# Another interleaving of three streams of work in a two-layer transformer kernel

**Profile.** How to read it: one execution, slowest core, us unless ns; L and a number is a source line. 1 busy time by engine, 2 the same in 40 slices (tenths; PEclk the granted TensorE clock), 3 DMA queues, 4 the chain that set the end, 5 groups by cost and what they waited for, 6 DMA issues and landing times.

```text
span 1110.5 us, 18458 instructions
## 1 busy us (share of the span) xinstructions
PE 914.2 (82%) x6280; PEld 562.6 (51%) x6280; DVE 760.6 (68%) x2756; ACT 569.6 (51%) x1450; POOL 88.6 (8%) x132
## 2 busy tenths in 40 slices
PE   2569879888989798979988898979897999896544
PEld 1335557545755565555654575546545564454111
DVE  2274766778677977788678867796779774376233
ACT  1445443866357644855295626673576434551441
POOL 0110110101001100110010000110011000000000
PEclk9758869898989899889989998989988995887556
DMA  6020020010000200020002000010002000000000
GB/s 202 0 73 1 15 63 1 1 56 23 1 6 17 63 1 6 2 77 1 1 6 72 7 1 6 16 63 1 6 9 65 1 1 6 1 1 5 1 1 5
DMA packets 12500, 24.50 MB, mean 22 GB/s; under 512 B 4413, under 2 KB 9118, under 8 KB 10870
## 3 DMA queue, kind: packets, MB, share of 16 engines
q1 hardware_dynamic: 12406, 23.31, 6.9%
HBM read 22.12 MB, written 1.18 MB: 21 GB/s over the span
## 4 chain that ended last, share of the span: by engine, by line
PE 60%; DVE 19%; ACT 11%; issue 8%; SPq 1%; DVEq 0%; POOL 0%; DMA 0%; POOLq 0%; ACTq 0%
PE ps L692 6%; PE ps L791 5%; PE ps L811 5%; PE ps L792 4%; PE ps L605 4%; PE ps L704 3%; PE ps L903 3%; PE ps L892 3%; PE ps L739 3%; PE ps L710 2%; PE ps L885 2%; PE ps L726 2%; ACT pr L1159 2%; PE ps L589 1%; DVE rank_in L1263 1%
## 5 line engine op out<-in xcount | busy, mean ns | idle before, releaser
L1063 ACT ACTIVATE probs<-sc,neg_top 128x208 f32<-128x208 f32 (+1 forms) x128 | 56.8, 444 | 134.7 <-DVE neg_top L1366 134.5
L1159 ACT ACTIVATE pr<-ps 128x512 f32<-128x512 f32 x160 | 86.5, 594 | 38.8 <-PE ps L892 35.0
L1073 ACT ACTIVATE probsT<-ps 128x384 f32<-128x384 f32 x96 | 46.9, 489 | 86.0 <-PE ps L726 84.9
L1366 DVE CUSTOM_DVE_ANT_0 sc<-ps,cst 128x208 f32<-128x208 f32 (+1 forms) x128 | 43.9, 343 | 57.1 <-PE ps L710 42.4
L1109 ACT ACTIVATE th<-ps 128x256 f32<-128x256 f32 x112 | 42.8, 382 | 74.2 <-PE ps L792 73.9
L791 PE MATMUL ps<-xfT,w 128*128 128x256 f32 x224 | 76.1, 422 | 1.8 <-DVE hid L1423 1.3
L739 PE MATMUL ps<-probsT,lat_win 80*32 80x128 f32 (+1 forms) x256 | 56.9, 308 | 20.4 <-ACT probsT L1073 20.4
L1356 DVE TENSOR_TENSOR got<-ps,rank_turn 96x512 f32<-96x512 f32 x96 | 65.3, 680 | 8.8 <-PE ps L692 8.6
L792 PE MATMUL ps<-xfT,w 128*128 128x256 f32 x224 | 68.5, 388 | 0.0
L1422 DVE SCALAR_TENSOR_TENSOR th<-th,ps 128x256 f32<-128x256 f32 x112 | 47.0, 419 | 26.2 <-ACT th L1109 24.3
L522 POOL TENSOR_TENSOR rstd<-var_e,cst 128x2 f32<-128x2 f32 x32 | 22.1, 692 | 533.8 <-DVE var_e L1251 533.8
(11 more groups left out here) (266 smaller groups left out, 2078.1 us busy)
## 6 DMA issues: line engine op xcount, KB each, us to landing
hot_low<-idx_dram SPq DMA_DIRECT2D x8, 1024.0 KB, 4.9
hot_high<-idx_dram SPq DMA_DIRECT2D x8, 512.0 KB, 6.9
hot_first<-idx_dram SPq DMA_DIRECT2D x8, 384.0 KB, 3.1
w<-in_w SPq DMA_DIRECT2D x3, 896.0 KB
xa<-in_x SPq DMA_DIRECT2D x8, 128.0 KB, 2.6
out<-fin SPq DMA_DIRECT2D x8, 128.0 KB, 1.8
cst<-in_consts SPq DMA_DIRECT2D x1, 570.0 KB
wpj<-in_wpj SPq DMA_DIRECT2D x1, 352.0 KB
```

The source lines that it names most:

```text
L1063: nc.scalar.activation(probs[:, u % 2, 0:n], sc[:, u % 2, 0:n], ACT.Exp, bias=neg_top[:, u % 2:u % 2 + 1], scale=-1.0, accum_out=total[:, ...
L1159: nc.scalar.activation(pr[:, i % PRS, :], ps[:, C0 + i % 2, :], ACT.Exp, scale=SCALE1)\
```

**Starting point.**

| what | value |
|---|---|
| time, median of 3 runs | 1116.34 us (1105.91 to 1117.71) |
| the profiled execution, own time | 1112.23 us |
| its span | 1110.5 us |
| its mean granted TensorE clock | 0.865 |
| TensorE busy | 914.2 us, 82% |
| VectorE busy | 760.6 us, 68% |
| ScalarE busy | 569.6 us, 51% |
| chain that ended last | TensorE 60%, VectorE 19%, ScalarE 11%, issue 8% |

**Reference program.**

```python
def reference(x, ...):                       # x: (8, 256, 128) float32
    # 8 heads; each query sees 96 keys: the last 64 and 32 picked by a top-k index
    x = _layernorm(x + _L0_attn_ref(x, ...))
    # 8 experts of width 176, the two best per token, and a shared one of width 352
    x = _layernorm(x + _L0_ffn_ref(x, ...))
    # a global causal attention, then a local one with a window of 32; 16 heads of 8
    x = _layernorm(x + _L1_attn_ref(x, ...))
    # gate over 8, two silu branches of width 128
    x = _layernorm(x + _L1_ffn_ref(x, ...))
    return x
```

**Change tried.** Only the letters of `ORDER` change, for TensorE (PE), ScalarE (ACT), VectorE (DVE) and GpSimd (POOL). Each string keeps its length and how often each letter stands in it: PE has 1184 letters (304 e, 584 q, 296 l), ACT 896, DVE 984, POOL 64. The strings of before and after agree in their first 100 letters on PE, 73 on ACT, 9 on DVE and 43 on POOL, and in their last 60, 53, 80 and 14. The string of SyncE (SP) is the same. The old strings repeat themselves in the middle; in the new ones the middle batches differ from each other in part. Cut to its core:

```diff
@@ -1597,43 +1597,43 @@
 ORDER = {
     "PE": (
         "eeeeeeeeqeeqqeqqqqqqqqqqqqqeqeqqqqeqqqqqqqeqeqqqqqqqeqqqqqeqqqeqqqqqqqeqeeqqqeqqeqqqqeqqqqqqqqqqqqqe"
-        "eeqqeqeeeqqqeqqeqeqqqqeeqeqqeeqqeeqqeqeeqqqeqeqqqqeeqeeeqeqqelqqlqqqqeqqqqqqeeqlqqqllqeleeqleqllelqq"
-        "lllqqlqqqqllqqqlqlqeqqlqqlqqeqeeqllleleelqqlqeqqlleeleeleelqeqqeleeqeeqleqqeeqqqleqeqqqqlqqqqqeeqqle"
-        "qlleqqeqlqqqqqqqqqeqqqeeqqlqqllqqeleeqleqlellqqqlllqqlqqqqllqqqlqlqeqlqqqlqqeqeeqllleleelqqlqeqqllee"
-        "leeleelqeqqeleeqeeqleqqeeqqqleqeqqqqlqqqqqeeqqleqlleqqeqlqqqqqqqqqeqqqeeqqlqqllqqeleeqleqlellqqqlllq"
-        "qlqqqqllqqqlqlqeqlqqqlqqeqeeqllleleelqqlqeqqlleeleeleelqeqqeleeqeeqleqqeeqqqleqeqqqqlqqqqqeeqqleqlle"
-        "qqeqlqqqqqqqqqeqqqeeqqlqqllqqeleeqleqlellqqqlllqqlqqqqllqqqlqlqeqlqqqlqqeqeeqllleleelqqlqeqqlleeleel"
-        "eelqeqqeleeqeeqleqqeeqqqleqeqqqqlqqqqqeeqqleqlleqqeqlqqqqqqqqqeqqqeeqqlqqllqqeleeqleqlellqqqlllqqlqq"
-        "qqllqqqlqlqeqlqqqlqqeqeeqllleleelqqlqeqqlleeleeleelqeqqeleeqeeqleqqeeqqqleqeqqqqlqqqqqeeqqleqlleqqeq"
-        "lqqqqqqqqqeqqqeeqqlqqllqqeleeqleqlellqqqlllqqlqqqqllqqqlqlqeqlqqqlqqeqeeqllleleelqqlqeqqlleeleeleelq"
-        "eqqeleeqeeqleqqeeqqqleqeqqqqlqqqqqeeqqleqllqqqlqqqqqqqqqqqqqqqqqqlqqllqqqlqqlqqqllqlqqqllqlqqlqqqllq"
-        "lqllqleeelelleeleleleeleleeleeleelleeleleleelellllllllllllllllllllllllllllllllllllll"
+        "qeeqqeeeeqqqeeqqqeeqqqqeeqeqqeeqqeeqqeqeqqqeeqqqqeqeqeeeqeqqelqqlqqqqeqqqqqqeelqqlqqlqeleeqleqqlellq"
+        "llqlqqqqlqlqqlqqlqleqlqqqlqqeqeeqleleelqqelqlqqleeleeleeqleeleelleqqeeqlqqqqqeeqqqqqqeqeqqqqeqqqlqlq"
+        "eqqqqelqlelqelqqqqqqqqqeqqeeqqqleleelqeleqlqqllqlqqqqllqlqqqllqqqqlqqellqllqeqeeqeeeqqqeleqqleqleqlq"
+        "qelqqqqeeleeleeleeqeleelllqqqqqqlqqqqqeqeqqelqlqeqqeqleqlelqqlqqqqqqqqqeqqeeqqqleleelqeleqlqqllqlqqq"
+        "qllqlqqqllqqqqlqqellqllqeqeeqeeeqqqeleqqleqleqlqqelqqqqeeleeleeleeqeleelllqqqqqqlqqqqqeqeqqelqlqeqqe"
+        "qleqlelqqlqqqqqqqqqeqqeeqqqleleelqeleqlqqllqlqqqqllqlqqqllqqqqlqqellqllqeqeeqeeeqqqleqqlqeeqqqeelqqq"
+        "eelqeleqeeleeleleelqqlllqqqqlqqqqqeqeqqelqlqeqqeqleqlelqqlqqqqqqqqqeqqeeqqqleleelqleqqleqllqlqqqqllq"
+        "lqqqllqqqqqqlelqlqlleqeeqeeeqqqleqqqlleelqqqleeleqeleleeleeleellqqeeqqqleqqeqqqeqqqqqleqeqleqqeqqlqq"
+        "llqqqqqqqleeeqqqqqqqqqqeeqqelelleqlqlqqllqqqlqellqlqqqlqqqqlqlelqeeqlqlqleeeqqqqqqleqqqeellqqqelqeel"
+        "qeleeleeleeleqqeelllqqqqlqqqqqeqeqqelqlqeqqeqlqllqqlqqqqqqqqqqqqqqqqqlqllqqlqqqlqqllqlqqllqlqqqlqllq"
+        "lqllqleeelelleeleeleleelleeleeleelleeleleleelellllllllllllllllllllllllllllllllllllll"
     ),
...
     "ACT": (
...
-        "qeeeeeqqqlqqqqqlqlleleqqeqqlqlqeleqeellqqeelleelleqllelllqllllqqqqlqqlqleeqlqleeeelleqlllqqeelleqllq"
-        "leelleeeeeqeqeeeeeqqqlqqqqqlqlleleqqeqqlqlqeleqeellqqeelleelleqllelllqllllqqqqlqqlqleeqlqleeeelleqll"
-        "lqqeelleqllqleelleeeeeqeqeeeeeqqqlqqqqqlqlleleqqeqqlqlqeleqeellqqeelleelleqllelllqllllqqqqlqqlqleeql"
...
+        "eeqqeeqqqqqqqqlqqqlqlellqeqeqqleqleeleqleeeelqellellqlllqllqqllllqqqqleelqlqeeleeleqqeeqeleqqelelqqe"
+        "llqeqelleelleeleeellqqqqqqqlqleqllelqqqeqqleqleeleqleeeelqellellqlllqllqqllllqqqqleelqlqeeleeleqqeeq"
+        "eleqqelelqqellqeqelleelleeleeellqqqqqqqlqleqllelqqqeqqleqleeleqleeeelqellellqlllqllqqllllqqqqleelqlq"
...
     "DVE": (
...
-        "eqeqeqeeqeeeeeeeeeeleeqeqeeqeeleeqqqeeqqqllqeqqleeqeqllqllqeqqllqellqqlqlqeqleqleqqeeeqeqqeeeqlqqleq"
-        "eqqlleqeqellellqlqqleqleqeqeqeeqeeeeeeeeeeleeqeqeeqeeleeqqqeeqqqllqeqqleeqeqllqllqeqqllqellqqlqlqeql"
-        "eqleqqeeeqeqqeeeqlqqleqeqqlleqeqellellqlqqleqleqeqeqeeqeeeeeeeeeeleeqeqeeqeeleeqqqeeqqqllqeqqleeqeql"
...
+        "lqeqleqeqeeeeeeeeeeeeeeleeqqqleqeqqeqqqeeqqqeqqqlleqlqqeellllqeqqllqeqqlleqlleqqleleeqeqqeeqeqqeeqlq"
+        "eqelqeqellelleqlqqlqeeeqeqleeqeqleeqlqqeeeeqeeqeeeeeeeqeelqqqlqqqeeqeqqlleleqeqqllllqeqqllqeqqlleqll"
+        "eqqleleeqeqqeeqeqqeeqlqeqelqeqellelleqlqqlqeeeqeqleeqeqleeqlqqeeeeqeeqeeeeeeeqeelqqqlqqqeeqeqqlleleq"
...
     "POOL": (
-        "eeeqeeleleqlelleleqlelleleqlelleleqlelleleqlelleleqlelllqlelllll"
+        "eeeqeeleleqlelleleqlelleleqlelleleqlelleleqellleelqlelllqlelllll"
```

More of the change, by code:

```diff
@@ L1611 @@
+        "llqqqqqqqleeeqqqqqqqqqqeeqqelelleqlqlqqllqqqlqellqlqqqlqqqqlqlelqeeqlqlqleeeqqqqqqleqqqeellqqqelqeel"
+        "qeleeleeleeleqqeelllqqqqlqqqqqeqeqqelqlqeqqeqlqllqqlqqqqqqqqqqqqqqqqqlqllqqlqqqlqqllqlqqllqlqqqlqllq"
+        "lqllqleeelelleeleeleleelleeleeleelleeleleleelellllllllllllllllllllllllllllllllllllll"
     ),
     "ACT": (
-        "eeeeeeeeeeeqeeqqqqqqeeqqqeeqeqeqqqeqeeqqqeqqeqqeeqqeeqeeqeqqeqqqqqqqeeqeeeeqeqeeeqqeqqeeqeqeeqqeeqee"
-        "eqeeqqqqeqeleqlqqlqqeleqeelqleelleeqllelllellqllllqqqqlqqlqleeqlqleeeelleqlllqqeelleqllqleelleeeeeqe"
@@ L1615 @@
-        "qeeeeeqqqlqqqqqlqlleleqqeqqlqlqeleqeellqqeelleelleqllelllqllllqqqqlqqlqleeqlqleeeelleqlllqqeelleqllq"
-        "leelleeeeeqeqeeeeeqqqlqqqqqlqlleleqqeqqlqlqeleqeellqqeelleelleqllelllqllllqqqqlqqlqleeqlqleeeelleqll"
-        "lqqeelleqllqleelleeeeeqeqeeeeeqqqlqqqqqlqlleleqqeqqlqlqeleqeellqqeelleelleqllelllqllllqqqqlqqlqleeql"
-        "qleeeelleqlllqqeelleqllqleelleeeeeqeqeeeeeqqqlqqqqqlqlleleqqeqqlqlqeleqeellqqeelleelleqllelllqllllqq"
-        "qqlqqlqleeqlqleeeelleqlllqqeelleqllqleelleeeeeqeqeeeeeqqqlqqqqqlqlleleqqeqqlqlqeleqeellqqeelleelleql"
@@ L1620 @@
-        "lelllqllllqqqqlqqlqleeqlqleeeelleqlllqqeelleqllqleelleeeeeqeqeeeeeqqqlqqqqqlqlllqqqqqlqlqlqqlqlqllqq"
-        "llqlllllqqllllqqqlqllleleeleleelellelleelleleelleeeellllllllllllllllllllllllllllllllllllllllllll"
+        "eeeeeeeeeeeqeeqqqqqqeeqqqeeqeqeqqqeqeeqqqeqqeqqeeqqeeqeeqeqqeqqqqqqqeeqeeqeeqeeeeqqeeqqeeqeqeeqqeeqe"
+        "eeqeqqqqeqeleqlqqlqelqeeelqlqeelleelleqllelllqllqlqlqqqlqlqlqeelqleeeeleqleeqqelllqqlleelleeleelleee"
+        "eeqqeeqqqqqqqqlqqqlqlellqeqeqqleqleeleqleeeelqellellqlllqllqqllllqqqqleelqlqeeleeleqqeeqeleqqelelqqe"
@@ new lines @@
+        "llqeqelleelleeleeellqqqqqqqlqleqllelqqqeqqleqleeleqleeeelqellellqlllqllqqllllqqqqleelqlqeeleeleqqeeq"
+        "eleqqelelqqellqeqelleelleeleeellqqqqqqqlqleqllelqqqeqqleqleeleqleeeelqellellqlllqllqqllllqqqqleelqlq"
+        "eeleeleqqeeqleqqeeqqeelqeelqelleeelleelellllqqqqqqqlqleqllelqqqeqqleqleeleqleeeelqllelleqlllqllqqlll"
+        "lqqqqlqeelqleeleeqelqqeeleqqleelqqlleelleelleleelleeeeqqqqqqqlqeqeqleqlllqqeqeqqleelqqeleeqelelellql"
+        "lqqlllllqllqllqeeqqeelqeeqllqelqqlqqeeleqqeelqeleqellelleelleeleelelqqqqqqqlqlqlllqqqqqllqqlqqllqqll"
@@ L1622 @@
+        "qllqlllllqllllqqqlqllleleeleleeleellelleellleelleeeellllllllllllllllllllllllllllllllllllllllllll"
     ),
     "DVE": (
-        "eeeeeqqeeqeqeeqeqeqeqeeeeqeqqqeeqqqqqqqqeqeqqqqqqqeqqqeqqeqqqeeqeqqeeqeqqeqeqeeeeqeqqqeeqqeeqeqeeqeq"
-        "qeeeeqeeqqeeeeeqqeqeeeqeqqeqeqqeeeeqeqleqeqllqqqlqqlelqelqqeeeqeqqeeelqeqqleqeqqlleqeqellellqlqqleql"
-        "eqeqeqeeqeeeeeeeeeeleeqeqeeqeeleeqqqeeqqqllqeqqleeqeqllqllqeqqllqellqqlqlqeqleqleqqeeeqeqqeeeqlqqleq"
-        "eqqlleqeqellellqlqqleqleqeqeqeeqeeeeeeeeeeleeqeqeeqeeleeqqqeeqqqllqeqqleeqeqllqllqeqqllqellqqlqlqeql"
@@ L1633 @@
-        "qqlqqlllqlqllleeleeleeeeleeeeeeeeeeeeeleeleelleleeelllllllllllllllllllllllllllllllll"
+        "eeeeeqqeeeqeqeeqeqeqeqeeeqeqqqeeqqqqqqqqeqeqqqqqqqeqqqeqqeqqqeeqeqqeeqeqqeqeqeeeeqeqqqeeqqeeeqeqeeqe"
+        "eqqeeeeqeeqqeeeeqqeqeeqeqqeqeqqeeeeqeqleqeqllqqlqlqqelqeleqqeqeeeqqeeqeqqlelqeqqlleqeqellellqeqqleqe"
+        "lqeqleqeqeeeeeeeeeeeeeeleeqqqleqeqqeqqqeeqqqeqqqlleqlqqeellllqeqqllqeqqlleqlleqqleleeqeqqeeqeqqeeqlq"
+        "eqelqeqellelleqlqqlqeeeqeqleeqeqleeqlqqeeeeqeeqeeeeeeeqeelqqqlqqqeeqeqqlleleqeqqllllqeqqllqeqqlleqll"
@@ new lines @@
+        "eqqleleeqeqqeeqeqqeeqlqeqelqeqellelleqlqqlqeeeqeqleeqeqleeqlqqeeeeqeeqeeeeeeeqeelqqqlqqqeeqeqqlleleq"
+        "eqqllllqeqqllqeqqlleqlleqqleleeqeqqeeqeqqeeqlqeqelqeqellelleqlqqlqeeqeqleqeqeeeeqeqqeeeleeeqlqeeqeee"
+        "eeelqqqlqqqeeqeqqlleleqeqqllllqeqqllqeqqlleqlleqqleleqeeqqeeqeqqeeqlqqeeqlqeelleelqlqqlqleqeqleeqeql"
+        "eeelqeqqeeeeeeeeeeeeeleeqqqleeqqqeqqqeelqlqqleeqelqqllqlqqllqeqqlqleqqlleleleqeqeqeeeqeqqeeeqeqqleql"
+        "qeellqqqlqlqlqlqeqeleqeqqeeleeeeqelqeeqeeeeeeeeeelqqqlqqqeeqeqqlleleqeqqlllqlqqllqqqllqlqqlqqlqlqqqq"
@@ L1634 @@
+        "qqqlqlllqlqllleeleeleeeeleeeeeeeeeeeeeleeleelleleeelllllllllllllllllllllllllllllllll"
     ),
     "POOL": (
-        "eeeqeeleleqlelleleqlelleleqlelleleqlelleleqlelleleqlelllqlelllll"
+        "eeeqeeleleqlelleleqlelleleqlelleleqlelleleqellleelqlelllqlelllll"
     ),
```

**After the run.** Change in run time: +1.2%.

| | before | after |
|---|---|---|
| time, median of 15 runs | 1109.41 us (1100.61 to 1118.1) | 1122.26 us (1116.49 to 1126.89) |
| ratio, 95% interval | 1 | 1.0125 [1.0094, 1.0156] |
| the profiled execution, own time | 1112.23 us | 1124.94 us |
| its span | 1110.5 us | 1123.2 us |
| its mean granted TensorE clock | 0.865 | 0.85 |

The new order is 1.25% slower. The page of after: its span, the busy time of the engines, the granted clock in 40 slices, and the engines' shares of the chain that ended last.

A forecast was written before the change was run, and what follows sets the result against it. The prediction took TensorE to bound the kernel: a quarter of its idle time filled, 16 us, plus a few us from the higher clock, 18 to 20 us together, gave 1098 us, between 1066 and 1126.

The forecast's parts named there:

- TensorE bounds the kernel; VectorE (94 of 120 us) and ScalarE (69) could not set the pace by themselves: From 420 to 540 us, about one batch: TensorE, busy for 106.6 of 120 us, sets the pace.
- the sum built on it: From 300 to 900 us: 16 us of idle time filled plus a few us from the clock, 18 to 20 us gained.
- two holes: In each batch, some 40 us apart: most TensorE idle time, waiting for masked probabilities (20.4 us) and transposed ones (16.7 us).
- few us from the clock: From 300 to 900 us, mean clock 0.93: a few us of work done at the higher clock instead of the lower.
- Nothing from the head, little from the tail: Kernel's two ends: no gain where TensorE's first 100 pieces stay, little where its last 60 stay.
- The strongest way to the other side: Six batches: new holes put 10 more us each at half clock, costing 5 us each; about 1146 us (slower by over 1%: 0.19).
- The other way named: Across the kernel: the reshuffle merely moves the holes, about 1115 us; called likely too (within 1%: 0.27).

**Why the prediction was wrong.**

**The main cause.** The new order is slower because from batch 3 on TensorE waits longer for VectorE than in the old order, by more than it waits less for ScalarE. Batches 3 to 5 (counted from 0; the stretch from the product with `wvo` that ends batch 2's queries to that of batch 5) lose 9.3 us, and the loss lies in the order behind 256 us: two further kernels join the first 256 us of one order to the rest of the other, and with the old rest the three batches take 358.7 and 358.8 us, with the new one 368.0 and 367.9, whichever order stands ahead. Little of it is the clock: products put into three of TensorE's waits, their results thrown away, give the new order a granted clock of 0.94 instead of 0.90, and it still takes 366.6 us. The old rest takes 358.8 us at the same 0.94. TensorE's own work is then as long in both (318.9 and 319.7 us), so the 7.8 us between them are time in which it has none of its own work to do, some 47 us against 39.1. By what each wait is for, and with the added products counted to the waits that they stand in, the waits for VectorE come to 38.6 us against 20.9, those for ScalarE to 8.9 against 15.6. Which of VectorE's waits carries how much of the loss is not shown.

The remainder of the kernel's 12.7 us in the profiled executions is 5.1 us in batch 6, of which no run isolates the cause, 3.5 us ahead of 256 us, 0.7 us in batch 2 and the tail, and 6.0 us that the last query stage gives back. The 3.5 us cannot be told from nothing (with the new order up to 256 us and the old one behind it the ratio to the kernel before is 1.0024 [0.9987, 1.0062]), but are not excluded either (the other way round it is 1.0068 [1.0037, 1.0098], against 1.0125 [1.0094, 1.0156] for the new order as a whole).

**The hole that is new.** In batches 3 to 5 the old order's longest waits were for its query steps, on VectorE and on ScalarE. What TensorE waited for there (us in total, times, longest), before:

```profile
PE ps L723 <- DVE probs L1375: 12.4, 9, 3.1
PE ps L739 <- ACT probsT L1073: 10.0, 6, 2.8
```

and after:

```profile
PE ps L589 <- DVE x L1255: 12.7, 3, 4.4
PE ps L863 <- DVE k_terms L461: 6.1, 3, 3.6
PE ps L847 <- ACT xcT L1118: 5.5, 3, 2.0
PE ps L605 <- issue: 5.4, 3, 2.3
PE ps L723 <- DVE probs L1375: 4.0, 6, 0.9
```

The largest, 4.1 to 4.4 us in each batch, is a wait for `x`, which VectorE normalises after a query stage's last product; it is not among the old order's waits at all. TensorE after that product, before:

```profile
493.69 1.91 PE L764 MATMUL ps<-wvo,headsT 128*128 128x128 f32 x8
496.24 1.24 PE L605 MATMUL ps<-cst,q_far_t 128*96 128x128 f32 x8 [0.63 <-issue]
...
497.80 0.40 PE L863 MATMUL ps<-ident_b,k_terms 128*128 128x128 bf16 x4
...
499.43 0.62 PE L856 MATMUL ps<-ident_b,q_terms 128*128 128x128 bf16 x8 [0.79 <-DVE qT L1515]
499.95 0.44 PE L589 MATMUL ps<-cst,x 128*128 128x128 f32 x2
```

and after:

```profile
500.35 1.16 PE L764 MATMUL ps<-wvo,headsT 128*128 128x128 f32 x8 [0.24 <-ACT headsT L1081]
501.34 1.04 PE L605 MATMUL ps<-cst,q_far_t 128*96 128x128 f32 x8
502.31 0.46 PE L704 MATMUL ps<-keysT,q_near 64*128 64x96 f32 x2
506.86 0.69 PE L589 MATMUL ps<-cst,x 128*128 128x128 f32 x2 [4.09 <-DVE x L1255]
...
514.20 0.63 PE L863 MATMUL ps<-ident_b,k_terms 128*128 128x128 bf16 x4
```

From the start of L764 to L589 it is 6.26 us before and 6.51 after, and VectorE ends its write of `x` 0.06 and 0.05 us ahead of L589: `x` comes about as late in both. The old order puts the second layer's second attention (L863, L856) into that time, 4.1 us after L764. In the new order this attention begins 13.9 us after L764, when TensorE has the experts to do, and the time is empty; the work behind it runs at the lower clock for a while (L589 takes 0.69 us instead of 0.44, and the granted clock is 0.55 from 510.75 to 516.72 us). That this hole is new is read from the traces; no run closed it with useful work, so how much of the 7.8 us it carries is argued, not shown.

**Point by point.**

- The step that failed is "TensorE bounds the kernel; VectorE (94 of 120 us) and ScalarE (69) could not set the pace by themselves", and with it the sum built on it, which took a quarter of TensorE's idle time, 16 us, as won by filling two holes. Over a whole batch TensorE is the busiest, and most query steps show no idle time on it. But between pieces other engines do set the pace: `x` from VectorE above, and a stretch of batch 3 in which ScalarE is busy for 15.76 of 16.23 us. That stretch keeps its 16.23 us at granted clocks of 0.67 and 0.94, and takes 14.88 us with two of ScalarE's table loads taken out.
- The two holes were named rightly, and the new order does close them: over the 600 us in the middle, TensorE's waits for the masked and the transposed probabilities fell from 37.1 to 8.5 us. The sum took closed holes for won time. The idle time there went from 64.3 to 62.7 us, not down by 16, since other holes opened.
- The "few us from the clock" went the other way, from 0.93 to 0.89. But little of the loss was the clock. Filling three of the waits with products whose results are thrown away brought it from 0.90 to 0.94 over batches 3 to 5, and the three batches shortened by 1.4 us of the 9.3 lost. Where TensorE is slow it waits less, where it is fast it waits longer, for the same engines.
- The Trainium skill ("TensorE: Matmul & The Clock Gate", section "HAM oscillation — how this bites in real kernels") counts the cost of throttling as the throttled time times one minus the ratio of the clocks. With the lower level at half of the upper, that product is one minus the mean granted clock, times the stretch. An estimate by this rule of the Trainium skill for batches 3 to 5 is (1 - 0.90) x 368.0 = 36.8 us after against (1 - 0.93) x 358.7 = 25.1 before, 11.7 us more. The runs disagree: with the added products in the waits the clock is 0.94, the estimate (1 - 0.94) x 366.6 = 22.0 us, 14.8 less than the 36.8, and 1.4 us came back. In the last query stage, which took 120.52 us at a clock of 0.80 with two table loads less on ScalarE and 107.09 at 0.94 without that, 13.4 us apart, the same estimate is 24.1 - 6.4 = 17.7 us, which is nearer.
- "Nothing from the head, little from the tail": the tail, from the last product with `wvo` to the end, held, at 144.9 us before and 145.4 after. For the head, which the prediction took from TensorE's first 100 letters, it is open: VectorE's strings agree in 9 letters only, and the ratios above leave room for a few us. That the last query stage would take 6.0 us less was not foreseen; put behind the old order from 856 us on, the new order's end gave a ratio of 1.0009 [0.9967, 1.0051].
- The strongest way to the other side, new holes elsewhere with half-clock work behind them, had the right direction and the new holes. But it priced the half-clock work, at 30 us in all, and the clock gave back 1.4 us of the 9.3 lost in three batches. The other way named, a reshuffle that merely moves the holes at about 1115 us, is what the idle time looks like; but it priced the move at nothing.

Two explanations fell on the way. In the new order one query step stands behind a block of the other two streams' pieces. Putting it ahead again gave 1130.94 us, no gain, though putting it behind cost the old order 47 us (1158.42 against 1111.15). Taking 2.57 us of table loads off ScalarE where the streams meet shortened that stretch by 1.35 us in batch 3 and by 1.22 in batch 4, lengthened it by 0.89 in batch 5, and shortened the three batches by 0.7.

**What to carry to other kernels.**

When several streams share in-order engines, closing a hole is not time won: sum all waits of the new order at the same clock as the old, and look at what stands in the gap where one stream waits for its own result. Useless work put into the waits tells a slow clock from a long wait: if the clock recovers and the time does not, another engine sets the length. Two orders that have done the same pieces at some point can be spliced there, and the loss is then located at the price of two runs.

**What the runs showed of the hardware.**

The lengths of the new order's stages of batches 3 to 7 repeated to 0.02 us between two executions (121.86, 122.32, 123.79, 124.25, 107.09 us in the new order; 121.84, 122.32, 123.77, 124.26, 107.09 with the old head and the new rest), although the mark of batch 1 came at 257.49 us in the one and at 249.76 in the other. The old order's single stages need not repeat: batch 3 took 118.95 us in the old order and 120.97 behind the new head, batch 5 120.54 and 118.76, and only their sum over batches 3 to 5 agreed, at 358.66 and 358.82. In the last of the new order's stages TensorE was busy for 95.66 us at a clock of 0.94 in the one and 98.47 us at 0.90 in the other, and the stage took the same 107.09 us.

A table load took 1.283 us on ScalarE and stood 0.01 to 0.03 us from its neighbours. The Trainium skill ("ScalarE: Activation LUTs", section "What ACT_TABLE_LOAD costs") gives about 1283 ns for the load and some 1380 ns more for a drain, 2.66 us for a switch. The trace agrees on the first number. The second is not seen here: two loads less took 2.44 us off ScalarE's busy time in the stretch (15.76 to 13.32), and 1.35 us off the stretch.
